# An attention loop written out over all pairs, and two value products moved behind four score products in a pair's second step

### What does this kernel compute?

```python
q4 = q.reshape(B, S, QH, D_HEAD)                       # QH = 16 query heads of 8
k4 = jnp.repeat(k.reshape(B, S, N_HEAD, D_HEAD), N_QUERY, axis=2)
v4 = jnp.repeat(v.reshape(B, S, N_HEAD, D_HEAD), N_QUERY, axis=2)
scores = jnp.einsum('bsnd,btnd->bnst', q4, k4) * scale
probs = jax.nn.softmax(scores, axis=-1)
a_dot = jnp.einsum('bnst,btnd->bsnd', probs, v4)
```

### Which lines change?

Each engine's attention is a plain sequence of eight bodies with no loop, so every iteration number and every wait count is a constant. In the second step of a pair (i == 1), `weigh_values` for both parts of step 0 stands behind all four `scores` and `max_scores`; before, part 0 stood after the first two. All other steps keep their order.

```diff
         def attention_loop(eng, body, before_last=None):
 
-            body(0, True, False)
-            with eng.Fori(1, PAIRS // SLOTS - 1) as it:
-                body(it, False, False)
-            if before_last:
-                before_last()
-            body(PAIRS // SLOTS - 1, False, True)
+            for it in range(PAIRS // SLOTS):
+                if before_last and it == PAIRS // SLOTS - 1:
+                    before_last()
+                body(it, it == 0, it == PAIRS // SLOTS - 1)
...
                             if q % 2 == 1:
-                                if i > 0:
+                                if i == 1:
+                                    for part in range(q // 2 * GROUP):
+                                        weigh_values(J, u % 2, 0, part)
+                                elif i > 1:
                                     weigh_values(J, u % 2, i - 1, q // 2)
                                 elif not (first and u == 0):
                                     weigh_values(J - 1, (u - 1) % 2, TILES - 1, q // 2)
```

### What did one profiled run look like?

One profiled execution on the slowest core, in us unless ns is written; L12 is line 12 of the kernel. 1 busy time (PEld: TensorE's weight loads), 2 busy tenths in 40 slices (PEclk: granted clock), 3 DMA queues, 4 the chain that ended last, 5 costly groups with the idle time before them and its releaser, 6 DMA issues.

```text
span 918.1 us, 21280 instructions
## 1 busy us (share of the span) xinstructions
PE 862.2 (94%) x7068; PEld 373.1 (41%) x7068; DVE 776.3 (85%) x967; ACT 652.4 (71%) x1251; POOL 246.3 (27%) x562
## 2 busy tenths in 40 slices
PE   7999988999999989998998999899989999999998
PEld 4666644333333333333333333333333333333655
DVE  3777778999999989998998999799989999931765
ACT  3555521788888878887887888688878888887442
POOL 6243311022233312222222222222313333322320
PEclk8999975999999999999999999999999999999999
DMA  3214320010000000000011011000000000000011
GB/s 101 76 64 131 98 93 24 10 35 32 28 25 26 27 27 26 26 26 26 26 32 36 16 34 31 30 24 28 26 27 26 26 27 26 3 2 1 24 35 34
DMA packets 31917, 32.44 MB, mean 35 GB/s; under 512 B 11544, under 2 KB 24664, under 8 KB 31832
## 3 DMA queue, kind: packets, MB, share of 16 engines
q1 hardware_dynamic: 31144, 30.59, 10.9%
q10 hardware_dynamic: 688, 0.59, 0.2%
HBM read 21.73 MB, written 8.39 MB: 33 GB/s over the span
## 4 chain that ended last, share of the span: by engine, by line
PE 87%; DVE 6%; issue 4%; ACT 2%; DMA 0%; POOL 0%; DVEq 0%; ACTq 0%
PE bank L968 35%; PE bank L981 30%; PE wide L873 5%; PE bank L884 5%; PE wide L874 4%; PE wide L933 3%; DVE m_neg L754 3%; DVE o_s L780 2%; PE bank L909 1%; PE bank L898 1%; PE bank L899 1%; PE bank L862 1%; PE bank L901 1%; ACT probs L608 1%; PE bank L891 1%
## 5 line engine op out<-in xcount | busy, mean ns | idle before, releaser
L608 ACT ACTIVATE probs<-bank 128x512 f32<-128x512 f32 x1024 | 556.1, 595 | 155.3 <-PE bank L968 95.8
L754 DVE TENSOR_REDUCE m_neg<-wide 128x1 f32<-128x1024 f32 x512 | 621.1, 1219 | 44.2 <-PE wide L933 42.3
L968 PE MATMUL bank<-q_op,k_op 64*128 64x512 f32 x1024 | 383.6, 452 | 13.9 <-issue 13.9
L933 PE MATMUL wide<-k_op,q_op 60*128 60x512 f32 x1024 | 386.2, 461 | 5.0 <-DVE m_neg L754 5.0
L981 PE MATMUL bank<-probs,v 128*32 128x256 f32 x4096 | 332.0, 396 | 22.4 <-DVE o_s L780 20.3
L968 PEld LDWEIGHTS bank<-q_op,k_op 64*128 64x128 f32 x1024 | 155.5, 187 | 234.2 <-ACT probs L608 201.2
L981 PEld LDWEIGHTS bank<-probs,v 128*32 128x32 f32 x4096 | 82.0, 108 | 209.6 <-ACT probs L608 173.6
L933 PEld LDWEIGHTS wide<-k_op,q_op 60*128 60x128 f32 x1024 | 156.6, 191 | 17.0 <-DVE m_neg L754 13.6
L462 POOL TENSOR_TENSOR r_sum<-o_s,neg 128x16 f32<-128x16 f32 x32 | 93.3, 2917 | 26.2 <-DVE o_s L780 26.2
L454 POOL COPY v<-v_all 128x72 f32 (+1 forms) x32 | 8.1, 253 | 259.4 <-PE bank L981 259.4
L671 DVE SCALAR_TENSOR_TENSOR gated<-th,wide 128x512 f32<-128x512 f32 x48 | 32.6, 679 | 49.0 <-ACT th L556 48.5
(11 more groups left out here) (86 smaller groups left out, 403.8 us busy)
## 6 DMA issues: line engine op xcount, KB each, us to landing
q_op<-q_spill SPq DMA_DIRECT2D x64, 128.0 KB
k_op<-k_spill SPq DMA_DIRECT2D x128, 64.0 KB
q_spill<-q_p SPq DMA_DIRECT2D x8, 512.0 KB, 3.7
q_op<-m_rows SPq DMA_DIRECT2D x248, 4.0 KB
x_n<-x SPq DMA_DIRECT2D x8, 256.0 KB, 2.9
x_r<-x SPq DMA_DIRECT2D x8, 256.0 KB, 3.4
k_spill<-k_p SPq DMA_DIRECT2D x8, 256.0 KB, 4.0
out<-out_c SPq DMA_DIRECT2D x8, 256.0 KB, 2.3
```

The costliest lines, as they stand in the source:

```text
L608: act.activation(probs[:, i % 2, g, 4 * half:4 * half + 4, :].rearrange("p t s -> p (t s)"), t_b[(4 * i + q) % 3][:, :], ACT.Exp, scale=SM ...
L754: dve.tensor_reduce(m_neg[:, par, g, st:st + 1], wide[g][:, :], AX.X, ALU.max, negate=True).then_inc(a_used, 1)
L933: i = mm(wide[g][:, 512 * half:512 * half + 512], q_op[rows, slot, P * st:P * st + P], k_op[rows, slot, 512 * half:512 * half + 512], star ...
L968: mm(t_b[idx % 3][:, :], k_op[rows, u, P * i:P * i + P], q_op[rows, u, 512 * half:512 * half + 512], start=True, stop=True).then_inc(t_rea ...
```

### What were the times without the change?

| what | before |
|---|---|
| time, median of 3 runs | 918.11 us (915.15 to 922.52) |
| the profiled execution's own time | 920.26 us |
| its span in the profile | 918.1 us |
| TensorE matmul busy | 862.2 us (94%) |
| VectorE busy | 776.3 us (85%) |
| ScalarE busy | 652.4 us (71%) |
| GpSimd busy | 246.3 us (27%) |
| row maxima (line 754) | 512 of 1219 ns, 621.1 us |
| mean granted TensorE clock | 0.965 of full speed |

### Faster or slower?

Faster: a run takes 4.4% less time than it did.

| | before | after |
|---|---|---|
| median | 918.66 us (4 runs, 915.15 to 922.52) | 877.59 us (4 runs, 876.29 to 880.44) |
| span of the profiled execution | 918.1 us | 875.7 us |
| VectorE transpose to transpose, an ordinary pair | 20.79 us | 20.04 us |
| pairs around the five jumps back | 23.60 to 25.0 us | 20.04 us |

The ratio after to before is 0.9556, 95% interval 0.9511 to 0.9602: faster by 41 us, where 30 us were forecast.

What follows compares the result with a forecast made beforehand. The prediction took VectorE to set the attention's pace. From 918.1 us it subtracted 18.9 us for the loop's jumps and 11.9 us for the order, giving 887.3, say 888 us, range 881 to 899.

Steps and rivals of the forecast that it cites:

- The loop: Attention's five jumps back: TensorE stands some 2.8 us at each; writing the loop out removes all five gaps, 18.9 us.
- the first products behind a jump at half the granted clock: TensorE after each of the five jumps back: its first products were said to run at half the granted clock.
- The way to end slower: Never-repeated code fetched too late: a 3.8 us gap in each of 24 middle pairs, about 978 us; slower by over 1%: 0.03.
- The order: Pair's second step: four pairs of products ahead of the value products remove VectorE's idle 0.41 us, 11.9 us over about 29 pairs.
- 18.6 us of TensorE's wait in 24 pairs: TensorE waiting for the transpose before the first value product, while products the next row maximum needs stand behind it.
- The premise that VectorE sets the pace: Attention: VectorE runs sixteen row maxima of about 1.23 us nearly back to back between transposes, one pair taking 20.79 us.

### Why was the prediction wrong about the size and right about the direction?

The forecast was 888 us in a range of 881 to 899; the kernel took 877.59 us.

- **The loop: right.** The forecast was 18.9 us for the five jumps back, and no new gaps in code that is written out. With the loop alone written out the kernel took 901.5 us, 17.9 us less, and every ordinary pair stayed at 20.80 us. Written out on TensorE alone it took 901.8 us. The cost was TensorE's own jump: 2.5 to 3.0 us of standing still, and a granted clock of 0.62 to 0.79 over the eight microseconds behind it. The prediction had the first products behind a jump at half the granted clock; behind the third that is so from the first product on, behind the others the clock fell up to 2 us later. The Trainium skill, "Runtime: NRT & Kernel Launch", section "Instruction fetch mechanics", says that a taken branch out of the prefetched window forces a fetch before execution goes on. The trace agrees that more is fetched: the instruction queue q8 moved 69 packets of 16 KB with TensorE's loop and 54 without, 15 more for five jumps. That TensorE stood waiting for them is not recorded, so the reason for the length of the gap stays inferred.
- **The way to end slower, code fetched too late with a gap in each of 24 middle pairs, 978 us: did not happen.** The pairs of the changed kernel follow each other at 20.03 to 20.05 us, until the last ones bring other work (20.17 to 22.08 us).
- **The order: right in kind, half its size.** This is the step that failed. The prediction read VectorE as the engine that sets the pace and priced the new order by VectorE's listed idle time after the transpose, 0.41 us in 29 pairs, 11.9 us. TensorE sets the pace. Work that nothing uses, added to each pair of the changed kernel, moved the time by 1.1 us for VectorE (0.36 us a pair) and by 1.0 us for ScalarE (0.31 us a pair), but by 14.0 us for TensorE (0.46 us in each of 30 pairs). So the price of the wait is what TensorE lost by it: the pair went from 20.79 to 20.04 us, 22.1 us in all. The prediction had such a price in front of it, 18.6 us of TensorE's wait in 24 pairs, or 0.78 us each, and set it aside for the smaller one. With the measured term the same sum is 918.1 - 18.9 - 22.1 = 877.1 us.
- **The premise that VectorE sets the pace, its maxima nearly back to back: wrong.** Maxima that stood 1.23 us apart were following TensorE, which takes 1.23 us for what comes between two of them: twice 0.33 us for a score product of each kind, and 0.57 us for one part of the value products. With their inputs ready the maxima run 1.15 us apart.
- **What was not foreseen: the two parts overlap.** With the order alone the kernel took 902.2 us, 17.2 us less, although each ordinary pair gained its 0.75 us. Its five jumps cost 23.0 us instead of 18.9 us; 3.3 of these 4.1 us are waits for the transpose that had been hidden behind the jumps.

The main cause of the 41 us, then, is time given back to TensorE, which bounds the attention: 18.9 us at five jumps of its loop, and 22.1 us in which its queue stood at a value product for VectorE's copy with score products ready behind it. These two are read from the pair intervals; by the times, the loop written out alone brought 901.5 us and the new order on top of it 877.6 us.

### What carries over to other kernels?

An instruction that waits at the head of an in-order queue costs what its engine loses, if that engine sets the pace; moving ready work ahead of it gave back most of that here (0.75 us a pair of a wait of 0.83), not only the idle time seen on a second engine (0.41). Instructions a constant distance apart without listed idle time do not yet show a full engine: compare the distance with the shortest one between the same instructions elsewhere (1.15 against 1.23 us here), or add a little spare work and see whether the time moves. Here a loop's jump was paid by the engine that bounds the body alone; writing out that engine gave the same 18 us as writing out all of them.

### What did the runs show of the hardware that was not expected?

TensorE stood still at each of the five jumps back, and its clock fell behind each of them. This is its timeline at the third jump of the kernel before:

```profile
498.93 0.64 PE L981 MATMUL bank<-probs,v 128*32 128x256 f32 x8
502.37 0.79 PE L968 MATMUL bank<-q_op,k_op 64*128 64x512 f32 x1 [2.80 <-issue]
502.51 0.79 PE L933 MATMUL wide<-k_op,q_op 60*128 60x512 f32 x1
```

and these are stretches of the same trace (window; us; busy time of TensorE, its weight loads, VectorE, ScalarE and GpSimd; granted clock; DMA share; GB/s):

```profile
336.00:344.00 8.00, 8.00 (x80) 2.99 (x84) 7.97 (x8) 6.99 (x14) 3.98 (x7) 1.00 0.01 3
...
501.00:509.00 8.00, 6.63 (x38) 2.47 (x40) 3.96 (x4) 3.26 (x6) 0.25 (x1) 0.57 0.20 66
```

From 501 to 509 us, a stretch that begins in the gap of 2.80 us, the granted clock was 0.57, the lower of its two levels (1.2 GHz) for most of the time, and a score product is listed with 0.79 us where it has 0.49 us at 2.4 GHz. Over the eight microseconds from the restart it was 0.62 behind this jump and 0.79 behind each of the other four, while their gaps were about as long (2.46 to 2.99 us). The five jumps cost 3.3 to 4.5 us each, more than their gaps; how much of the difference is the clock was not isolated. For the five jumps, an instruction queue moved 15 packets of 16 KB more than with TensorE's loop written out (69 against 54). The jumps of the other four engines, still there when only TensorE's loop was written out, left no mark on the pair intervals.
